# Feed-forward stage: x split into hi and lo rows and turned by transposing transfers of SyncE's queue instead of by TensorE

## The chip, the cores and the metric

The kernel runs on one core of one Trainium2 chip. The metric is the device time of one execution in microseconds. All stages of the kernel are one program, which is launched once.

## What is computed

The input is x, 8 x 1024 tokens of 512 features, float32. Every token is layer-normalised. The result is x + s * g: s is a self-attention of 16 heads with a relative bias added to the probabilities, layer-normalised again, and g is the silu of a spiking feed-forward, which is the part that the change touches.

```python
x = L0_attn_x
xn = _layernorm(x, axis=-1)
s = _L0_attn_ref(xn, Wq, Wk, Wv, bias_table, ln_gamma, ln_beta)
...
h = jnp.square(jax.nn.relu(jnp.einsum('bsd,fd->bsf', xn, W_fc)))    # 512 -> 2048
y = jnp.einsum('bsf,df->bsd', h, W_proj)                            # 2048 -> 512
...
# five steps: mem = 0.9 * mem + y - (mem > 1); spikes counted and divided by 5
g = _silu(mean_of_spikes)
x = x + s * g
```

## The kernel before

The program has three stages. `prepare_weights` loads the weights, scales them and splits each into a hi and a lo part in f16. `feed_forward` goes through the tokens in 16 chunks of 512. `attention` goes through the 8 sequences; it reads what the feed-forward left in HBM: the transposed xn (`xnT`), the membrane results (`gate`) and the rows of the bias table (`table_rows`).

A product of two float32 operands is made of three f16 products, hi x hi, hi x lo and lo x hi (`TERMS`), so each operand must stand in SBUF as a pair. For the first product (`fc`, L425 to L436) the moving operand is `xnT_part`: xn transposed, features on the partitions, in four blocks k of 128 features, with two parts, and two buffers (`par`) for odd and even chunks. For each of the 16 blocks f of hidden features `fc` runs 12 matmuls of 128x512 (4 blocks k, 3 terms) into one of two banks of `ps_fc`. ACT takes the relu, DVE squares it, ACT makes the hi part and DVE the lo part of the hidden block, and `proj` (L438 to L451) runs 12 matmuls per block f into `ps_y`, two blocks behind `fc` (`LAG`).

The order on each engine is written out by hand, slot by slot: `chunk` on each engine loops over f, and inside a slot fixed conditions on f place the work of the neighbouring chunks. During chunk c the operand of chunk c + 1 is prepared:

- SP loads x of the next chunk (`load_x`, L382) once xnT of the present one is stored;
- DVE takes the statistics in slot f = 1 (`statistics`), ACT the root in slot 2, and DVE writes the four token tiles of `xn`, float32, in slot 4 (`normalise`, L568);
- PE transposes them in slots 6, 8, 10 and 12 (`transpose`, L413 to L423): for each feature block k four transposes of 128x128 float32, one per token tile t, into a bank of `ps_t`;
- ACT copies the bank as the hi part in slots 7, 9, 11, 13 (`part_hi`, L490), and DVE subtracts for the lo part in slots 8, 10, 12, 14 (`part_lo`, L571);
- SP stores both parts to HBM (L391), loads the next x, copies a sixteenth of the bias table (L399) and stores the gate of two chunks ago (L72).

Besides, DVE runs 14 steps of the spiking recurrence per chunk (`spiking.recurrence`), one per slot from f = 3 on. Before chunk 0 the statistics, the normalising, the transposes and both parts run once with nothing beside them.

Of the kernel before, what the change touches and what calls it, by code (L numbers as in the profile page):

```python
# [15 lines left out]
ALU = mybir.AluOpType  # L16
ACT = mybir.ActivationFunctionType
F32 = mybir.dt.float32
F16 = mybir.dt.float16
# [3 lines left out]
P = 128  # L23
BANK = 512
# [16 lines left out]
def wait(eng, s, value):  # L41

    if not (isinstance(value, int) and value <= 0):
        eng.wait_ge(s, value)  # L44
# [276 lines left out]
def feed_forward(nc, d, w, spiking, NC):  # L321
# [4 lines left out]


    LAG = 2
    with ExitStack() as ctx:  # L329
        sb = lambda name, shape, dt: ctx.enter_context(nc.sbuf_tensor(name, shape, dt))  # L330
        pt = lambda name, shape, dt: ctx.enter_context(nc.psum_tensor(name, shape, dt))
# [2 lines left out]
        y_ready, lif, norm_loaded = spiking.y_ready, spiking.lif, spiking.norm_loaded  # L334
        x_in = sb("x_in", [P, 4, 512], F32)
        xn = sb("xn", [P, 4, 512], F32)
        xnT = sb("xnT_part", [P, 2, 2, EB, 512], F16)
        stats = sb("stats", [P, 4, 6], F32)
        mv = sb("mv", [P, 4, 2], F32)
# [4 lines left out]
        y = spiking.y  # L344
        ps_y = pt("ps_y", [P, 4, BANK], F32)
        ps_fc = pt("ps_fc", [P, 2, BANK], F32)
        ps_t = pt("ps_t", [P, 2, BANK], F32)

        x_loaded = sem("x_loaded")
        rows_stored = sem("rows_stored")  # L350
# [2 lines left out]
        rstd_guess = sem("rstd_guess")  # L353
        newton = sem("newton")
        xn_ready = sem("xn_ready")
        xt_ps = sem("xt_ps")
        xt_hi = sem("xt_hi")
        xt_lo = sem("xt_lo")
        xt_stored = sem("xt_stored")
        fc_done = sem("fc_done")  # L360
        relu_done = sem("relu_done")
# [7 lines left out]
        def chunks(eng, body, last):  # L369

            body(0, 0)
            body(1, 1)
            pairs = (last - 1) // 2
            for i in range(1, pairs + 1):
                body(i * 2, 0)
                body(i * 2 + 1, 1)
            for c in range(2 * pairs + 2, last + 1):
                body(c, c % 2)

        @block.sync  # L380
        def _(sp):
            def load_x(c):  # L382
                wait(sp, xn_ready, c * 4)
                sp.dma_start(x_in[:], d["x"].rearrange("(c t p) e -> c p t e", p=P, t=4)[c]).then_inc(x_loaded, 16)

            def chunk(c, par, ahead=True):

                sp.wait_ge(xt_hi, c * 4 + 4)
                sp.wait_ge(xt_lo, c * 4 + 4)
                for part in range(2):  # L390
                    sp.dma_start(d["xnT"][:, part].rearrange("c (k p) s -> c p k s", p=P)[c],  # L391
                                 xnT[:, par, part]).then_inc(xt_stored, 16)
                if ahead:
                    load_x(c + 1)


                of_chunk = lambda t: t.rearrange("(c h) p n -> c h p n", h=heads)[c]
                ext = d["table_ext"].unsqueeze(1).broadcast_to(d["table_rows"].shape)
                sp.dma_start(of_chunk(d["table_rows"]), of_chunk(ext)).then_inc(rows_stored, 16)  # L399
                if not (isinstance(c, int) and c < 2):  # L400
                    spiking.store(sp, c - 2)

            heads = d["table_ext"].shape[0] // NC
            load_x(0)
            for dst, name in ((spiking.gamma, "gamma"), (spiking.beta, "beta")):
                sp.dma_start(dst[:], bass.AP(tensor=d[name].tensor, offset=0, ap=[[0, P], [1, 512]])).then_inc(norm_loaded, 16)
            chunks(sp, chunk, NC - 2)
            chunk(NC - 1, (NC - 1) % 2, ahead=False)
            sp.wait_ge(xt_stored, 32 * NC)
            sp.wait_ge(rows_stored, 16 * NC)  # L410

        @block.tensor
        def _(pe):  # L413
            def transpose(c, k):

                if k == 0:
                    pe.wait_ge(xn_ready, c * 4 + 4)
                n = c * 4 + k
                wait(pe, xt_hi, n - 1)
                wait(pe, xt_lo, n - 1)  # L420
                for t in range(4):
                    last = nc.tensor.transpose(ps_t[:, k % 2, t * P:(t + 1) * P], xn[:, t, k * P:(k + 1) * P], ident[:])
                last.then_inc(xt_ps, 1)  # L423

            def fc(c, par, f):  # L425
                n = c * FB + f
                if f == 0:
                    pe.wait_ge(xt_lo, c * 4 + 4)
                    pe.wait_ge(xt_hi, c * 4 + 4)
                wait(pe, relu_done, n - 1)  # L430
                m = 0
                for k in range(EB):
                    for a, b in TERMS:
                        last = nc.tensor.matmul(ps_fc[:, f % 2, :], w["fc"][:, a, k, f * P:(f + 1) * P],  # L434
                                                xnT[:, par, b, k, :], start=(m == 0), stop=(m == 11))
                        m += 1  # L436
                last.then_inc(fc_done, 1)

            def proj(c, f):
                n = c * FB + f  # L440
                pe.wait_ge(lo_done, n + 1)
                pe.wait_ge(hi_done, n + 1)
                for t in range(4):
                    if f == 0:
                        wait(pe, y_ready, (c - 1) * 4 + t + 1)
                    for m, (a, b) in enumerate(TERMS):
                        last = nc.tensor.matmul(ps_y[:, t, :], hid_part[:, f % 4, a, t * P:(t + 1) * P],  # L447
                                                w["pr"][:, b, f, :], start=(f == 0 and m == 0), stop=(f == FB - 1 and m == 2))
                    if f == FB - 1:
                        last.then_inc(y_ps, 1)  # L450
                    elif t == 3:  # L451
                        last.then_inc(proj_done, 1)

            def chunk(c, par, ahead=True):
                for f in range(FB):
                    fc(c, par, f)
                    if f >= LAG:
                        proj(c, f - LAG)
                    elif not (isinstance(c, int) and c == 0):
                        proj(c - 1, FB + f - LAG)  # L460
                    if ahead and f in (6, 8, 10, 12):
                        transpose(c + 1, (f - 6) // 2)

            for k in range(EB):
                transpose(0, k)
            chunks(pe, chunk, NC - 2)
            chunk(NC - 1, (NC - 1) % 2, ahead=False)
            for f in range(FB - LAG, FB):
                proj(NC - 1, f)
# [12 lines left out]
        def _(act):  # L482
# [4 lines left out]
                act.wait_ge(var_logged, c + 1)  # L487
                nc.scalar.activation(rs[:, 2, :], rs[:, 1, :], ACT.Exp, scale=-0.5).then_inc(rstd_guess, 1)

            def part_hi(c, par, k):  # L490
                act.wait_ge(xt_ps, c * 4 + k + 1)
                if k == 0:
                    wait(act, xt_stored, (c - 1) * 32)
                nc.scalar.activation(xnT[:, par, 0, k, :], ps_t[:, k % 2, :], ACT.Copy).then_inc(xt_hi, 1)

            def hid_hi(c, f):
                n = c * FB + f
# [4 lines left out]
            def chunk(c, par, ahead=True):  # L502
                first = isinstance(c, int) and c == 0
                for f in range(FB):
                    n = c * FB + f
                    if f:
                        hid_hi(c, f - 1)
                    elif not first:
                        hid_hi(c - 1, FB - 1)
                    if f == 2 and not first:  # L510
                        copy_y(c - 1)
                    act.wait_ge(fc_done, n + 1)
                    wait(act, sq_done, n - 1)
                    nc.scalar.activation(relu[:, f % 2, :], ps_fc[:, f % 2, :], ACT.Relu).then_inc(relu_done, 1)  # L514
                    if f < 3 and not (isinstance(c, int) and c < 2):
                        spiking.sigmoid(c - 2, f)
                    if ahead and f == 2:
                        root(c + 1)
                    if ahead and f in (7, 9, 11, 13):
                        part_hi(c + 1, 1 - par, (f - 7) // 2)  # L520

            def copy_y(c):

# [4 lines left out]

            load_exp_ln_tables(nc, act)
            root(0)  # L530
            for k in range(EB):
                part_hi(0, 0, k)
            chunks(act, chunk, NC - 2)
            chunk(NC - 1, (NC - 1) % 2, ahead=False)
            hid_hi(NC - 1, FB - 1)
# [3 lines left out]
        def _(dve):  # L539
# [15 lines left out]
            def normalise(c):  # L555
# [7 lines left out]
                dve.wait_ge(newton, c * 4 + 3)  # L563
                nc.vector.tensor_tensor(rs[:, 6, :], rs[:, 5, :], rs[:, 2, :], ALU.mult).then_inc(newton, 1)
                dve.wait_ge(newton, c * 4 + 4)
                wait(dve, xt_ps, c * 4)
                for t in range(4):
                    nc.vector.tensor_scalar(xn[:, t, :], x_in[:, t, :], mv[:, t, 0:1], rs[:, 6, t:t + 1],  # L568
                                            ALU.subtract, ALU.mult).then_inc(xn_ready, 1)

            def part_lo(c, par, k):  # L571
                dve.wait_ge(xt_hi, c * 4 + k + 1)
                nc.vector.tensor_tensor(xnT[:, par, 1, k, :], ps_t[:, k % 2, :], xnT[:, par, 0, k, :],  # L573
                                        ALU.subtract).then_inc(xt_lo, 1)

            def square(c, f):
                n = c * FB + f
# [11 lines left out]
            def chunk(c, par, ahead=True):  # L589
                first = isinstance(c, int) and c == 0  # L590
                for f in range(FB):
# [10 lines left out]
                        statistics(c + 1)  # L602
                    if ahead and f == 4:
                        normalise(c + 1)
                    if ahead and f in (8, 10, 12, 14):
                        part_lo(c + 1, 1 - par, (f - 8) // 2)

            statistics(0)
            normalise(0)
            for k in range(EB):  # L610
                part_lo(0, 0, k)
            chunks(dve, chunk, NC - 2)
            chunk(NC - 1, (NC - 1) % 2, ahead=False)
            hid_lo(NC - 1, FB - 1)
# [776 lines left out]
```

## Time and profile before

| | |
|---|---|
| time, median of 3 runs | 3731.57 us (3731.06 to 3733.22) |
| the profiled execution: its own time | 3732.06 us |
| the profiled execution: its span | 3730.3 us |
| mean granted clock of TensorE | 0.979 |
| busy PE / DVE / ACT / POOL | 3529.2 / 2738.0 / 2687.1 / 1577.9 us |
| feed-forward stage: first fc matmul to about its end | 82 to 1430 us |
| DMA, mean over the span | 70 GB/s |

The span runs from the first to the last instruction; the execution's own time lies 1.8 us above it. The busy time of an engine says what share of the span it worked, as an average over the three stages, so it doesn't say who limits any one of them. The rows that the prediction rests on stand in a section below.

### The profile page before, as it was taken

What the parts mean: (1) busy time and instruction counts of PE and PEld (TensorE: products, weight loads), DVE (VectorE), ACT (ScalarE), POOL (GpSimd) and SP (SyncE); (2) the same over time, 40 slices, a digit from 0 to 9 for tenths busy, and PEclk for the clock granted to TensorE, in tenths of its full rate; (3) what the DMA queues carried; (4) which work ended last, traced back from release to release, by engine and by line L of the source; (5) the groups of instructions that cost most, each with busy time, mean ns of one, the idle gap of its engine ahead of it and who ended that gap; (6) DMA issues with size and microseconds to landing.
All of it is one profiled execution on the core that took longest, in us unless ns stands there. A gap on an engine that the chain in (4) does not pass through costs nothing.

```text
span 3730.3 us, 57349 instructions
## 1 busy us (share of the span) xinstructions
PE 3529.2 (95%) x20204; PEld 1498.2 (40%) x20204; DVE 2738.0 (73%) x4090; ACT 2687.1 (72%) x4941; POOL 1577.9 (42%) x898
## 2 busy tenths in 40 slices
PE   3999999999999996899999999999999999999985
PEld 1444444444444443343343343433433434334331
DVE  5376666666667667777877877778787787787776
ACT  4233333333433332999999999999999999999994
POOL 1000000000000000367677776776777767767766
PEclk6999999999999998999999999999999999999997
DMA  4011111111111102122232231232322322232221
GB/s 171 29 41 41 41 41 41 41 44 66 41 48 45 41 29 71 55 57 87 80 102 75 80 115 58 89 106 74 89 88 78 94 80 86 86 96 82 75 74 63
DMA packets 141421, 261.03 MB, mean 70 GB/s; under 512 B 19248, under 2 KB 52784, under 8 KB 140624
## 3 DMA queue, kind: packets, MB, share of 16 engines
q1 hardware_dynamic: 141136, 257.37, 21.9%
q8 instruction: 162, 2.65, 0.3%
q14 instruction: 123, 1.01, 0.1%
HBM read 155.77 MB, written 59.83 MB: 58 GB/s over the span
## 4 chain that ended last, share of the span: by engine, by line
ACT 38%; issue 18%; DVE 3%; PE 2%; ACTq 0%; POOL 0%; SPq 0%; DMA 0%; DVEq 0%
ACT recurrence_or_probs L1042 25%; ACT s_sb L1048 13%; PE st_ps L978 1%; PE acc L993 0%; DVE s_sb L1101 0%; ACTq L44 0%; PE s_ps L967 0%; DVE recurrence_or_probs L90 0%; PE misc L936 0%; PE misc L925 0%; DVE kst L1255 0%; DVE recurrence_or_probs L94 0%; DVE recurrence_or_probs L92 0%; DVE nat L1135 0%; DVE gate_or_tokens L1187 0%
## 5 line engine op out<-in xcount | busy, mean ns | idle before, releaser
L1101 DVE TENSOR_SCALAR_CACHE_REDUCE s_sb<-s_ps 128x1024 f32<-128x1024 f32 x1024 | 1244.6, 1222 | 424.0 <-PE s_ps L967 394.0
L1294 POOL TENSOR_TENSOR recurrence_or_probs<-recurrence_or_probs,toep 128x2048 f32<-128x2048 f32 (+3 forms) x384 | 1321.7, 3459 | 301.1 <-ACT recurrence_or_probs L1042 301.1
L1048 ACT ACTIVATE s_sb<-s_sb,nmax 128x1024 f32<-128x1024 f32 x1024 | 1270.1, 1240 | 7.2 <-DVE s_sb L1101 6.6
L1042 ACT ACTIVATE recurrence_or_probs<-st_ps 128x512 f32<-128x512 f32 x2048 | 1188.9, 678 | 16.3 <-PE st_ps L978 16.3
L978 PE MATMUL st_ps<-qst,kst 99*128 99x512 f16 x2048 | 677.7, 387 | 60.6 <-ACT recurrence_or_probs L1042 44.3
L434 PE MATMUL ps_fc<-xnT_part,w_fc 128*128 128x512 f16 x3072 | 706.1, 380 | 1.4 <-DVE xnT_part L573 1.4
L447 PE MATMUL ps_y<-w_pr,hid_part 128*128 128x512 f16 x3072 | 704.5, 379 | 0.0
L514 ACT ACTIVATE relu<-ps_fc 128x512 f32<-128x512 f32 x256 | 152.9, 597 | 733.1 <-PE ps_fc L434 733.1
L967 PE MATMUL s_ps<-kst,qst 96*128 96x512 f16 x2048 | 614.2, 381 | 8.9 <-DVE s_sb L1101 8.9
L1329 POOL MEMSET unit<- 128x16 f32 x1 | 0.1, 112 | 1408.3 <-POOLq L329 1408.3
L993 PE MATMUL acc<-recurrence_or_probs,val 128*32 128x512 f32 x4096 | 549.1, 609 | 4.6 <-POOL recurrence_or_probs L1294 4.6
L581 DVE TENSOR_TENSOR hid<-relu 128x512 f32<-128x512 f32 x256 | 177.1, 692 | 453.4 <-ACT relu L514 453.4
L978 PEld LDWEIGHTS st_ps<-qst,kst 99*128 99x128 f16 x2048 | 195.7, 98 | 707.7 <-ACT recurrence_or_probs L1042 598.9
L447 PEld LDWEIGHTS ps_y<-w_pr,hid_part 128*128 128x128 f16 x3072 | 300.6, 98 | 362.5
L434 PEld LDWEIGHTS ps_fc<-xnT_part,w_fc 128*128 128x128 f16 x3072 | 300.9, 98 | 351.8 <-issue 2.2
L1048 ACT ACTIVATION_READ_ACCUMULATOR s_sb<-s_sb,nmax 128x1 f32 x1024 | 298.4, 291 | 0.0
L500 ACT ACTIVATE hid_part<-hid 128x512 f16<-128x512 f32 x256 | 160.7, 628 | 160.8 <-DVE hid L581 160.8
L967 PEld LDWEIGHTS s_ps<-kst,qst 96*128 96x128 f16 x2048 | 199.8, 98 | 149.6 <-DVE s_sb L1101 11.2
L908 PE MATMUL misc<-w_v,xT 128*128 128x128 f16 x3072 | 194.8, 220 | 10.8 <-DVE val L1107 9.3
L925 PE MATMUL misc<-xT,w_q 128*128 128x512 f16 x768 | 190.1, 384 | 13.0 <-DVE before_key L1258 10.8
L908 PEld LDWEIGHTS misc<-w_v,xT 128*128 128x128 f16 x3072 | 184.2, 98 | 42.2 <-DVE val L1107 9.5
L925 PE MATMUL misc<-xT,w_k 128*128 128x512 f16 x768 | 188.2, 381 | 8.4 <-DVE nat L1137 6.6
(117 smaller groups left out, 2542.9 us busy)
## 6 DMA issues: line engine op xcount, KB each, us to landing
toep<-table_rows SPq DMA_DIRECT2D x32, 2048.0 KB, 8.1
qst<-nat SPq DMA_DIRECT2D x384, 64.0 KB, 2.0
kst<-nat SPq DMA_DIRECT2D x384, 64.0 KB, 2.0
x_in<-in_x SPq DMA_DIRECT2D x16, 1024.0 KB, 7.3
xnT<-xnT_part SPq DMA_DIRECT2D x32, 512.0 KB, 4.3
gate<-gate_or_tokens SPq DMA_DIRECT2D x16, 1024.0 KB, 4.3
xT<-xnT SPq DMA_DIRECT2D x32, 512.0 KB, 9.7
x_or_gate<-gate SPq DMA_DIRECT2D x64, 256.0 KB, 2.9
```

The source lines that it names most:

```text
L434: last = nc.tensor.matmul(ps_fc[:, f % 2, :], w["fc"][:, a, k, f * P:(f + 1) * P], xnT[:, par, b, k, :], start=(m == 0), stop=(m == 11))
L447: last = nc.tensor.matmul(ps_y[:, t, :], hid_part[:, f % 4, a, t * P:(t + 1) * P], w["pr"][:, b, f, :], start=(f == 0 and m == 0), stop=(f ...
L581: nc.vector.tensor_tensor(hid[:, f % 2, :], relu[:, f % 2, :], relu[:, f % 2, :], ALU.mult).then_inc(sq_done, 1)
L908: last = nc.tensor.matmul(misc[:, q * P:(q + 1) * P], xT[:, a, k, t * P:(t + 1) * P], w["v"][:, bb, k, s.next_hg * P:(s.next_hg + 1) * P], ...
L925: last = nc.tensor.matmul(misc[:], ww[:, a, k, s.ahead_hg * P:(s.ahead_hg + 1) * P], xT[:, bb, k, c * 512:(c + 1) * 512], start=(n == 0), ...
L967: last = nc.tensor.matmul(s_ps[:, i % 2, c * 512:(c + 1) * 512], qst[0:ROWS, par, j, st * P:(st + 1) * P], kst[0:ROWS, par, j, c * 512:(c ...
L978: nc.tensor.matmul(st_ps[:, j % 2, :], kst[:ROWS + SUBTRACTED, s.par, j, tb * P:(tb + 1) * P], qst[:ROWS + SUBTRACTED, s.par, j, half * 51 ...
L993: last = nc.tensor.matmul(acc[j * HD:(j + 1) * HD, :], val[:, par, tb, j * HD:(j + 1) * HD], prob[:, k % PROBS, j, :], start=(tb == 0), st ...
L1042: nc.scalar.activation(prob[:, k % PROBS, j, :], st_ps[:, j % 2, :], ACT.Exp).then_inc(p_done, 1)
L1048: nc.scalar.activation(s_sb[:, i % 4, :], s_sb[:, i % 4, :], ACT.Exp, bias=nmax[:, par, j, st:st + 1], scale=-1.0, accum_out=den[:, par, j ...
L1101: nc.vector.tensor_scalar(s_sb[:, i % 4, :], s_ps[:, i % 2, :], -1.0, None, ALU.mult, ALU.min, accum_out=nmax[:, par, j, st:st + 1]).then_ ...
L1294: nc.gpsimd.tensor_tensor(tile, tile, toep[:, par, :, at:at + width], ALU.add).then_inc(biased, 1)
```

## The change

`xn` is no longer transposed as float32. ACT writes the hi part of each token tile in its natural layout (tokens on the partitions) into the new `xn_part`, DVE the lo part beside it, and SP then issues one transposing transfer for each 128x128 block of each part: 2 parts x 4 token tiles x 4 feature blocks, 32 a chunk, from `xn_part` into the same places of `xnT_part`. The transfers of a chunk share one semaphore (`xt_turned`), and fc and the store of xnT wait until all 32 have landed. `TURNED` is its count per chunk: 32 transfers by 16.

- PE: `transpose` and the buffer `ps_t` are gone.
- ACT: `part_hi` reads `xn` from SBUF, not PSUM, one token tile at a time, in slots 5, 6, 7, 8.
- DVE: `part_lo` likewise, in slots 6, 7, 8, 9. `normalise` now waits for the parts of the chunk before, not for its transposes.
- SP: `turn(c + 1)` is queued behind the transfers of chunk c; it waits for fc of chunk c - 1 (which frees the buffer) and its stored xnT, and then for each token tile of hi, and after these of lo.
- Before chunk 0 the same happens once with nothing beside it.

```diff
+    TURNED = 2 * 4 * EB * 16
...
+        xn_part = sb("xn_part", [P, 2, 4, 512], F16)
...
-        ps_t = pt("ps_t", [P, 2, BANK], F32)
...
+            def turn(c, par):
+
+                wait(sp, fc_done, (c - 1) * FB)
+                wait(sp, xt_stored, (c - 1) * 32)
+                for part, done in ((0, xn_hi), (1, xn_lo)):
+                    for t in range(4):
+                        sp.wait_ge(done, c * 4 + t + 1)
+                        for k in range(EB):
+                            sp.dma_start(xnT[:, par, part, k, t * P:(t + 1) * P], xn_part[:, part, t, k * P:(k + 1) * P],
+                                         transpose=True).then_inc(xt_turned, 16)
+
             def chunk(c, par, ahead=True):
 
-                sp.wait_ge(xt_hi, c * 4 + 4)
-                sp.wait_ge(xt_lo, c * 4 + 4)
+                sp.wait_ge(xt_turned, (c + 1) * TURNED)
...
+                if ahead:
+                    turn(c + 1, 1 - par)
...
+            turn(0, 0)
             chunks(sp, chunk, NC - 2)
...
-            def transpose(c, k):
-
-                if k == 0:
-                    pe.wait_ge(xn_ready, c * 4 + 4)
-                n = c * 4 + k
-                wait(pe, xt_hi, n - 1)
-                wait(pe, xt_lo, n - 1)
-                for t in range(4):
-                    last = nc.tensor.transpose(ps_t[:, k % 2, t * P:(t + 1) * P], xn[:, t, k * P:(k + 1) * P], ident[:])
-                last.then_inc(xt_ps, 1)
-
             def fc(c, par, f):
                 n = c * FB + f
                 if f == 0:
-                    pe.wait_ge(xt_lo, c * 4 + 4)
-                    pe.wait_ge(xt_hi, c * 4 + 4)
+                    pe.wait_ge(xt_turned, (c + 1) * TURNED)
...
-                    if ahead and f in (6, 8, 10, 12):
-                        transpose(c + 1, (f - 6) // 2)
-
-            for k in range(EB):
-                transpose(0, k)
...
-            def part_hi(c, par, k):
-                act.wait_ge(xt_ps, c * 4 + k + 1)
-                if k == 0:
-                    wait(act, xt_stored, (c - 1) * 32)
-                nc.scalar.activation(xnT[:, par, 0, k, :], ps_t[:, k % 2, :], ACT.Copy).then_inc(xt_hi, 1)
+            def part_hi(c, t):
+                act.wait_ge(xn_ready, c * 4 + t + 1)
+                if t == 0:
+                    wait(act, xt_turned, c * TURNED)
+                nc.scalar.activation(xn_part[:, 0, t, :], xn[:, t, :], ACT.Copy).then_inc(xn_hi, 1)
...
-                    if ahead and f in (7, 9, 11, 13):
-                        part_hi(c + 1, 1 - par, (f - 7) // 2)
+                    if ahead and f in (5, 6, 7, 8):
+                        part_hi(c + 1, f - 5)
...
-                wait(dve, xt_ps, c * 4)
+                wait(dve, xn_lo, c * 4)
+                wait(dve, xn_hi, c * 4)
...
-            def part_lo(c, par, k):
-                dve.wait_ge(xt_hi, c * 4 + k + 1)
-                nc.vector.tensor_tensor(xnT[:, par, 1, k, :], ps_t[:, k % 2, :], xnT[:, par, 0, k, :],
-                                        ALU.subtract).then_inc(xt_lo, 1)
+            def part_lo(c, t):
+                dve.wait_ge(xn_hi, c * 4 + t + 1)
+                if t == 0:
+                    wait(dve, xt_turned, c * TURNED)
+                nc.vector.tensor_tensor(xn_part[:, 1, t, :], xn[:, t, :], xn_part[:, 0, t, :], ALU.subtract).then_inc(xn_lo, 1)
...
-                    if ahead and f in (8, 10, 12, 14):
-                        part_lo(c + 1, 1 - par, (f - 8) // 2)
+                    if ahead and f in (6, 7, 8, 9):
+                        part_lo(c + 1, f - 6)
```

How the rows of two queues move. PE in chunk 0, from slot 5 on, before (`ps_t` is the bank of the transposes, `ps_fc` that of fc, `ps_y` that of proj):

```order
L434 MATMUL ps_fc<-xnT_part,w_fc 128x512 x12
L447 MATMUL ps_y<-w_pr,hid_part 128x512 x12
L434 MATMUL ps_fc<-xnT_part,w_fc 128x512 x12
L447 MATMUL ps_y<-w_pr,hid_part 128x512 x12
L422 MATMUL ps_t<-ident,xn 128x128 x4
L434 MATMUL ps_fc<-xnT_part,w_fc 128x512 x12
L447 MATMUL ps_y<-w_pr,hid_part 128x512 x12
```

and of the change, from the start of the stage:

```order
L426 UNCONDITIONAL_BRANCH
L436 MATMUL ps_fc<-xnT_part,w_fc 128x512 x36
L449 MATMUL ps_y<-w_pr,hid_part 128x512 x12
L436 MATMUL ps_fc<-xnT_part,w_fc 128x512 x12
L449 MATMUL ps_y<-w_pr,hid_part 128x512 x12
```

The transposes in slots 6, 8, 10 and 12 are gone, and so are the 16 ahead of the first fc; nothing else on PE moves.

SP from the start of the stage to the end of chunk 1, before:

```order
L384 DMA x_in<-in_x 128x4x512
L406 DMA gamma_row<-in_gamma 128x512
L406 DMA beta_row<-in_beta 128x512
L391 DMA xnT<-xnT_part 128x4x512 x2
L384 DMA x_in<-in_x 128x4x512
L399 DMA table_rows<-table_ext 128x1x1151
L391 DMA xnT<-xnT_part 128x4x512 x2
L384 DMA x_in<-in_x 128x4x512
L399 DMA table_rows<-table_ext 128x1x1151
```

and of the change:

```order
L385 DMA x_in<-in_x 128x4x512
L419 DMA gamma_row<-in_gamma 128x512
L419 DMA beta_row<-in_beta 128x512
L395 DMA_TRANSPOSE xnT_part<-xn_part 128x128 x32
L402 DMA xnT<-xnT_part 128x4x512 x2
L385 DMA x_in<-in_x 128x4x512
L410 DMA table_rows<-table_ext 128x1x1151
L395 DMA_TRANSPOSE xnT_part<-xn_part 128x128 x32
L402 DMA xnT<-xnT_part 128x4x512 x2
L385 DMA x_in<-in_x 128x4x512
L410 DMA table_rows<-table_ext 128x1x1151
```

Thirty-two transposing transfers stand ahead of each pair of stores; from chunk 2 on the gate's store stands ahead of them too.

## Rows read from the trace of the kernel before

**Rows 1.** The page, part 2: busy tenths in 40 slices of 93.3 us.

```profile
PE   3999999999999996899999999999999999999985
...
DVE  5376666666667667777877877778787787787776
```

**Rows 2.** Table of stretches, with its columns: chunk 3, and the stage.

```profile
core 0: us, PE busy (x) PEld busy (x) DVE busy (x) ACT busy (x) POOL busy (x), PEclk, DMA share, GB/s
...
332.37:416.99 84.62, 84.62 (x401) 39.43 (x400) 58.19 (x69) 29.21 (x45) 0.00 (x0) 1.00 0.13 45
82.01:1430.00 1347.99, 1347.99 (x6357) 627.04 (x6358) 888.45 (x1049) 452.50 (x704) 0.00 (x0) 1.00 0.13 43
```

**Rows 3.** Waits of PE from 80 to 1430 us: in total, times, longest.

```profile
PE ps_fc L434 <- DVE xnT_part L573: 1.4, 1, 1.4
```

**Rows 4.** Timeline of PE in chunk 3: start, us, instructions.

```profile
368.63 0.60 PE L422 MATMUL ps_t<-ident,xn 128*128 128x128 f32 x4
369.06 2.75 PE L434 MATMUL ps_fc<-xnT_part,w_fc 128*128 128x512 f16 x12
...
374.24 1.03 PE L434 MATMUL ps_fc<-xnT_part,w_fc 128*128 128x512 f16 x4
```

**Rows 5.** Groups by line, 96 to 1420 us: busy, mean ns, idle before.

```profile
L500 ACT ACTIVATE hid_part<-hid 128x512 f16<-128x512 f32 x251 | 157.5, 628 | 157.6 <-DVE hid L581 157.6
...
L573 DVE TENSOR_TENSOR xnT_part<-ps_t,xnT_part 128x512 f16<-128x512 f32 x60 | 41.0, 684 | 0.0
...
L494 ACT ACTIVATE xnT_part<-ps_t 128x512 f16<-128x512 f32 x60 | 35.5, 591 | 0.0
...
L568 DVE TENSOR_SCALAR xn<-x_in,mv,rs 128x512 f32<-128x512 f32 x60 | 28.7, 542 | 0.5
```

**Rows 6.** Timeline of chunk 3, slots 1 to 5.

```profile
342.18 2.47 DVE L545 BATCH_NORM_STATS2 stats<-x_in 128x6 f32<-128x512 f32 x4
...
354.85 0.37 SPq L72 DMA_DIRECT2D gate<-gate_or_tokens  x1
...
361.06 0.60 ACT L514 ACTIVATE relu<-ps_fc 128x512 f32<-128x512 f32 x1 [2.57 <-PE ps_fc L434]
...
361.33 1.92 DVE L568 TENSOR_SCALAR xn<-x_in,mv,rs 128x512 f32<-128x512 f32 x4
```

**Rows 7.** SP's transfers by line, min/median/max: issue in ns, landing in us.

```profile
L391 SPq DMA_DIRECT2D xnT<-xnT_part x32: 359/438/1932, 82.0 to 1345.5; - x32
...
L384 SPq DMA_DIRECT2D x_in<-in_x x16: 389/1047/1061, 64.1 to 1261.4; - x16
DMA to landing us min/median/max: 5.5/7.3/8.5
...
L399 SPq DMA_DIRECT2D table_rows<-table_ext x16: 1037/1304/1325, 84.1 to 1346.1; - x16
...
L853 SPq DMA_DIRECT2D qst<-nat x384: 521/591/1717, 1469.6 to 3582.1; - x192
...
DMA to landing us min/median/max: 1.9/2.0/4.1
```

**Rows 8.** Waits of SP from 60 to 1430 us.

```profile
SPq L389 <- DVE xnT_part L573: 938.8, 16, 83.4
```

**Rows 9.** Timeline of the start of the stage.

```profile
74.06 1.92 DVE L568 TENSOR_SCALAR xn<-x_in,mv,rs 128x512 f32<-128x512 f32 x4
...
76.03 1.97 PE L422 MATMUL ps_t<-ident,xn 128*128 128x128 f32 x8 [25.44 <-DVE xn L568]
...
82.01 9.59 PE L434 MATMUL ps_fc<-xnT_part,w_fc 128*128 128x512 f16 x36 [1.42 <-DVE xnT_part L573]
...
91.44 2.75 PE L447 MATMUL ps_y<-w_pr,hid_part 128*128 128x512 f16 x12
```

**Rows 10.** Table of stretches (columns as in 2): PE's clock at the start.

```profile
76.03:82.01 5.98, 3.91 (x17) 3.01 (x17) 2.77 (x4) 2.39 (x4) 0.00 (x0) 0.50 0.00 0
82.01:85.40 3.39, 3.39 (x9) 1.18 (x10) 0.00 (x0) 0.00 (x0) 0.00 (x0) 0.50 0.73 240
```

More of the change, by code:

```diff
@@ L355, in feed_forward @@
         xn_ready = sem("xn_ready")
-        xt_ps = sem("xt_ps")
-        xt_hi = sem("xt_hi")
-        xt_lo = sem("xt_lo")
+        xn_hi = sem("xn_hi")
+        xn_lo = sem("xn_lo")
+        xt_turned = sem("xt_turned")
         xt_stored = sem("xt_stored")
@@ L530, in _ @@
             root(0)
-            for k in range(EB):
-                part_hi(0, 0, k)
+            for t in range(4):
+                part_hi(0, t)
             chunks(act, chunk, NC - 2)
@@ L604, in chunk @@
                         normalise(c + 1)
-                    if ahead and f in (8, 10, 12, 14):
-                        part_lo(c + 1, 1 - par, (f - 8) // 2)
+                    if ahead and f in (6, 7, 8, 9):
+                        part_lo(c + 1, f - 6)
             statistics(0)
             normalise(0)
-            for k in range(EB):
-                part_lo(0, 0, k)
+            for t in range(4):
+                part_lo(0, t)
             chunks(dve, chunk, NC - 2)
```

## The prediction

> **What bounds the kernel now.** I read the profile from the outside in. The 40 slices come first [rows 1]: the feed-forward stage fills the second to the fifteenth, with PE at 9 tenths and DVE, the next, at 7 or less. The table of stretches then gives one chunk in the middle of the stage, chunk 3, from its first matmul to that of chunk 4: 84.62 us, of which PE is busy 84.62, DVE 58.19 and ACT 29.21, at a granted clock of 1.00; over the whole stage PE is busy 1347.99 of 1347.99 us [rows 2]. The waits of PE in the stage hold one entry, 1.4 us before the first chunk [rows 3]. So here an instruction taken off PE shortens the stage by its own time, and work for DVE, ACT or SP costs nothing until PE waits for it. The attention stage behind keeps its instructions and its inputs; I let it shift as a whole and count nothing in it.
>
> **Removed from PE.** The timeline of PE [rows 4] shows one slot with transposes: four of them start at 368.63 and the matmuls behind them at 369.06, so they cost 0.43 us; the next set of fc matmuls starts at 374.24, which makes a slot without transposes 5.18 us. Sixteen such slots are 82.88, and the chunk takes 84.62, so four sets cost 1.74 us a chunk. Fifteen chunks (0 to 14) carry them: 15 x 1.74 = **-26.1 us**. The transposes of chunk 0 stand before the first fc matmul and belong to the start, below.
>
> **Moved on ACT and DVE.** The count stays at four and four a chunk. A hi part written from SBUF should cost what its like costs now, 628 ns (L500) for 591 (L494); a lo part, 684 ns now with an operand in PSUM (L573), I leave as it is [rows 5]. DVE would have 24.69 us a chunk free, so this I cost at nothing: what hides it is PE's 82.88 us, and if that cover were gone it would be the 4 x 0.04 us on ACT. They also come earlier. In chunk 3 relu of f = 5 starts at 361.06 and ends at 361.66, and normalise starts its four xn tiles at 361.33 [rows 6]; the first tile is done some 0.54 us later [rows 5], at 361.87, so ACT waits 0.2 us for it, and the first hi part is ready at about 362.50, **30.1 us** into the chunk. The next three follow one slot apart (f = 6, 7, 8), the last at about 45.5 us, and the lo parts one slot behind (f = 6 to 9), the last at about 54. PE needs relu of f only for fc of f + 2, so 0.2 us on ACT reach nobody.
>
> **Added on SP.** Each chunk issues 32 transfers of 128x128 f16, 32 KB each; call the time from one to the next T, and the landing of the last 2.0 us after its issue (what the 64 KB transfers from SBUF to SBUF take now, median [rows 7]). No row shows a transposing transfer, so T is bounded. From below, by the shortest issue of a plain one, 0.36 us (the minimum of L391). From above, by transfers that don't overlap at all, each issued when the last has landed: 2.0 us. Between them stand the plain issues of SP [rows 7]: 0.44 for a 512 KB store, 0.59 for the 64 KB copies in SBUF, of which 24 follow one another at that pace, and 1.30 for the 575 KB table copy. The copies in SBUF are nearest in place and size, but a transpose must take its source rows apart into pieces far smaller than theirs, so I go by the dearest single issue, **T = 1.30**, and keep 0.36 and 2.0 as ends.
>
> What the trace shows of transposes is PE's price, 0.43 us for four of fp32. The Trainium skill ("VectorE: DVE Perf Modes", The three transpose paths) gives 1309 ns for a 128x128 bf16 transpose by DMA against 390 ns by TensorE, which speaks against this change; put in place of T it would give the same sum within 0.3 us. No row here tests it.
>
> Within a chunk the queue needs 32 x 1.30 + 2.0 = 43.6 us after the first hi part, so the next chunk's operand is complete 73.7 us in, 9 us before PE wants it at 82.88; counted from the last hi part, 16 lo transfers and up to 4 hi ones end at 45.5 + 20 x 1.30 + 2.0 = 73.5, the same. Hidden, then, and **0 us**. The limit is T = (82.88 - 30.1 - 2.0)/32 = 1.59. What queues behind them on SP is the store of xnT, the load of x for the chunk after (issue to landing 7.3 us, wanted 9.8 us into the chunk, at 342.18 [rows 6]) and the table copy. SP now waits for its next chunk for 938.8 us in the stage [rows 8], and the gate's store of chunk 3 is issued at 354.85 [rows 6], before the first hi part, so none of them comes later than today.
>
> **The start of the stage** is not hidden: PE has nothing to do before chunk 0 is transposed. Now [rows 9]: the first xn tile is begun at 74.06, PE transposes from 76.03, and fc starts at 82.01. With the change: first tile 74.60, first hi part 75.23, the other parts faster than the queue takes them, 32 x 1.30 = 41.6, landing 2.0: fc starts at 118.8, **+36.8 us**. (At T = 0.36 it would be 88.8, +6.8; at 2.0, 141.2, +59.2.)
>
> **The clock.** PE is granted 0.50 (the level of 1.2 GHz) while it transposes and in the first 3.4 us of fc, then 1.00 [rows 2, 10]; a matmul takes 0.43 us there against 0.216 (12 in 2.59) at full clock, and the 36 matmuls before 91.44 took 9.43 us for 7.78, a loss of 1.65. Now no transposes run ahead. If fc still runs slow for only 3.4 us, nothing changes; if 6.0 us more are slow, 3.0 us more are lost. I take **+1.5**.
>
> **The sum**: -26.1 + 36.8 + 0 + 1.5 = **+12.2 us** on the profiled execution's own 3732.06 us: 3744.3. The median of the runs is 0.5 us lower, which gives **3744 us**, +0.33%. About 0.2%, 7.5 us, is what a measurement of this kernel can tell from no change. In T the sum is 32 T - 29.4: zero at T = 0.92, -7.5 at 0.68, +7.5 at 1.15.
>
> **The rivals.**
> *Cheap transfers, faster.* If a transpose goes out like the plain 64 KB copies, T = 0.59, the start costs +14.1 and the sum is -26.1 + 14.1 + 1.5 = -10.5: 3721 us. It decides below T = 0.92. For it: 24 such copies really follow at 0.59, and 32 KB is half their size. The Trainium skill ("Advanced Engine Details and Errata", X-Bar Transpose (TRN2)) says that transposing DMAs are as fast as regular ones; by that rule this case is the outcome. Against it: the longer issues of 1.05 to 1.30 that SP shows in this very stage, and the finer pieces. At the lower end, T = 0.36, it gives -17.9 or, with no loss of clock, -19.4: 3712 us.
> *The queue becomes the bound, much slower.* Above T = 1.59, SP sets the pace: a chunk then lasts 30.1 + 32 T + 2.0. At T = 2.0 that is 96.1, 13.2 more than 82.88, 15 times 198, with the start at +59.2: 198 + 59.2 - 26.1 + 1.5 = +233: 3964 us. PE would show a wait before each fc of f = 0. For it: a landing of 2.0 us if the transposes exclude one another; against: plain transfers overlap.
> *The transposes were free.* Were PE's 0.43 us only time that something else would take, the 26.1 would not come back: 3744 + 26 = 3770 us. Rows 2 to 4 speak against it, as the slots differ by just this time.
>
> **How the numbers follow.** The forecast's case (T from 0.92 to 1.59, from 0 to +21 us, 3732 to 3753) gets 0.40; cheap transfers 0.35; the queue as bound 0.22; the free transposes 0.03. Faster by over 0.2% is the cheap case below T = 0.68: 0.27. Within 0.2% are T from 0.68 to 1.15: 0.08 of the cheap case and 0.17 of the forecast's, 0.25. Slower is the rest, 0.23 + 0.22 + 0.03 = 0.48. The range runs from 3714, T just over 0.36, to 3964, where a tenth is left above for a queue slower still.
>
> **What would show it.** In the changed profile: no ps_t rows, fc and proj sets 2.59 us apart throughout and a chunk of 82.9 us; 512 transposing issues, whose spacing is T; fc of chunk 0 at about 119 us; no wait of PE between chunks; the attention stage as long as before. A first fc before 106 us, or any wait of PE at each chunk's start, makes the forecast wrong, the one towards faster, the other towards much slower.

## The result, and the profile after

| | before | changed |
|---|---|---|
| median of 12 runs | 3732.07 us (3730.85 to 3733.75) | 3739.88 us (3738.16 to 3741.79) |
| ratio | | 1.0021, 95% interval 1.0012 to 1.0030 |
| span of the profiled execution | 3730.3 us | 3737.6 us |
| mean granted clock | 0.979 | 0.978 |

The change makes the kernel 7.8 us slower. 3744 us was forecast, +0.33%, in a range from 3714 to 3964; the measured +0.21% (0.12 to 0.30) is clear of zero, and lies at the 0.2% that the forecast took as the bound of no change.

From the page of the changed kernel: slices, PE's group of fc, and the new transfers with their time to landing:

```profile
PE   2799999999999996899999999999999999999985
...
PEclk7899999999999998999999999999999999999998
...
L436 PE MATMUL ps_fc<-xnT_part,w_fc 128*128 128x512 f16 x3072 | 707.0, 380 | 66.2 <-DMA xnT_part<-xn_part 66.2
...
xnT_part<-xn_part SPq DMA_TRANSPOSE x512, 2.4
```

Against [rows 1], PE's second slice has fallen from 9 to 7 tenths; the group of fc carries one idle time of 66.2 us ahead of it, released by a DMA, where the wait for DVE in [rows 3] was 1.4. (PE waits from the stage's beginning, so only a part of the 66.2 is new.)

**The start.** The timeline of the changed kernel, which answers to [rows 9]:

```profile
73.33 1.92 DVE L567 TENSOR_SCALAR xn<-x_in,mv,rs 128x512 f32<-128x512 f32 x4
73.91 2.19 ACT L492 ACTIVATE xn_part<-xn 128x512 f16<-128x512 f32 x4 [1.41 <-DVE xn L567]
74.56 40.70 SPq L395 DMA_TRANSPOSE xnT_part<-xn_part  x32
75.16 2.49 DVE L574 TENSOR_TENSOR xn_part<-xn,xn_part 128x512 f16<-128x512 f32 x4
116.45 0.94 SPq L402 DMA_DIRECT2D xnT<-xnT_part  x2
...
116.48 8.88 PE L436 MATMUL ps_fc<-xnT_part,w_fc 128*128 128x512 f16 x29 [66.17 <-DMA xnT_part<-xn_part]
```

ACT and DVE have all eight parts ready by 77.7 us, and then there is only the queue: 32 transfers in 40.70 us, T = 1.27 us. The first fc matmul moves from 82.01 to 116.48, **+34.5 us**.

**A chunk.** The table of stretches (its columns first) over one chunk's length, the timeline of PE where chunk 3 begins, and that of SP in chunk 3:

```profile
core 0: us, PE busy (x) PEld busy (x) DVE busy (x) ACT busy (x) POOL busy (x), PEclk, DMA share, GB/s
...
357.23:440.11 82.88, 82.88 (x386) 37.54 (x385) 58.19 (x69) 29.45 (x45) 0.00 (x0) 1.00 0.19 57
```

```profile
357.23 2.75 PE L436 MATMUL ps_fc<-xnT_part,w_fc 128*128 128x512 f16 x12
359.82 2.75 PE L449 MATMUL ps_y<-w_pr,hid_part 128*128 128x512 f16 x12
362.41 0.81 PE L436 MATMUL ps_fc<-xnT_part,w_fc 128*128 128x512 f16 x3
```

```profile
384.89 0.36 SPq L72 DMA_DIRECT2D gate<-gate_or_tokens  x1
392.67 42.65 SPq L395 DMA_TRANSPOSE xnT_part<-xn_part  x32
436.53 0.93 SPq L402 DMA_DIRECT2D xnT<-xnT_part  x2
```

The 82.88 us run from the last set of fc in chunk 2 (357.23) to that in chunk 3; PE is busy in all of it, with no set of transposes between fc and proj. Against 84.62 in [rows 2] that is 1.74 less. Chunk 3 begins at 362.41, one slot of 5.18 later: the first transfer goes out 30.3 us into the chunk, and the stores, which wait for all 32, at 74.1 us. PE wants the operand at 82.9, 8.8 us later. This is the slowest of the fifteen chunks: in the trace the others have their stores between 71.0 and 74.0 us.

**The account**, from the two traces: +34.5 at the start; -26.1 for fifteen chunks; +0.8 for the clock. These are +9.2 us, and the last matmul of fc starts at 1437.0 instead of 1428.0, +9.0. From there to the end of the span it is 2300.6 us instead of 2302.3, -1.7, which gives the spans' +7.3. Over the traces of all nine kernels of this case, in which the instructions of that part are the same, it lies between 2300.4 and 2306.2 us, so 1.7 is no more than one execution differs from another.

The clock's part, in the table of stretches of the changed kernel, beside [rows 10]:

```profile
116.48:121.54 5.06, 5.05 (x13) 1.80 (x14) 0.00 (x0) 0.00 (x0) 0.00 (x0) 0.51 0.81 252
121.54:125.00 3.46, 3.46 (x18) 1.57 (x17) 0.73 (x2) 1.82 (x3) 0.00 (x0) 1.00 1.03 394
```

fc runs at the level of 1.2 GHz for 5.06 us instead of 3.39. Some four matmuls more at 0.43 instead of 0.216 us are the 0.8 us. That this comes of the change is not shown. Before, 6 us of transposes ran ahead of fc, now it follows on idle time; but of the experiments below no_turn, with the transposes ahead, takes longer for the first 36 matmuls of fc than start_only, with idle time ahead, and hybrid, with transposes again, takes least. From the timelines of hybrid, no_turn and start_only:

```profile
81.65 9.46 PE L457 MATMUL ps_fc<-xnT_part,w_fc 128*128 128x512 f16 x36 [1.41 <-DVE xnT_part L601]
...
81.62 10.64 PE L457 MATMUL ps_fc<-xnT_part,w_fc 128*128 128x512 f16 x36 [1.42 <-DVE xnT_part L601]
...
116.76 10.15 PE L452 MATMUL ps_fc<-xnT_part,w_fc 128*128 128x512 f16 x36 [66.69 <-DMA xnT_part<-xn_part]
```

So the 0.8 may be a difference between two executions.

### The profile page after: what moved, and what is told of

The parts are those of the page before. It is cut to its first block, busy times and chain, and to the rows that moved or that the text cites. A ratio compares the mean times of both kernels' runs of the same rounds, so it can differ in the third digit from the quotient of the medians.

```text
span 3737.6 us, 57300 instructions
## 1 busy us (share of the span) xinstructions
PE 3495.5 (94%) x19948; PEld 1465.9 (39%) x19948; DVE 2734.4 (73%) x4090; ACT 2688.5 (72%) x4941; POOL 1576.4 (42%) x898
## 4 chain that ended last, share of the span: by engine, by line
ACT 38%; issue 18%; DVE 3%; PE 1%; POOL 1%; ACTq 0%; SPq 0%; DMA 0%; DVEq 0%; POOLq 0%
ACT recurrence_or_probs L1042 24%; ACT s_sb L1048 13%; POOL recurrence_or_probs L1294 1%; DVE s_sb L1101 0%; ACTq L44 0%; PE st_ps L978 0%; PE s_ps L967 0%; PE acc L993 0%; DVE recurrence_or_probs L90 0%; DVE kst L1255 0%; PE misc L925 0%; DVE recurrence_or_probs L94 0%; DVE recurrence_or_probs L92 0%; DVE nat L1135 0%; DVE gate_or_tokens L1187 0%
## 5 line engine op out<-in xcount | busy, mean ns | idle before, releaser
L436 PE MATMUL ps_fc<-xnT_part,w_fc 128*128 128x512 f16 x3072 | 707.0, 380 | 66.2 <-DMA xnT_part<-xn_part 66.2
L908 PE MATMUL misc<-w_v,xT 128*128 128x128 f16 x3072 | 194.9, 221 | 10.8 <-DVE val L1107 9.3
L925 PE MATMUL misc<-xT,w_q 128*128 128x512 f16 x768 | 189.9, 384 | 13.0 <-DVE before_key L1258 10.8
```

The costliest lines, as they stand in the source:

```text
L908: last = nc.tensor.matmul(misc[:, q * P:(q + 1) * P], xT[:, a, k, t * P:(t + 1) * P], w["v"][:, bb, k, s.next_hg * P:(s.next_hg + 1) * P], ...
L925: last = nc.tensor.matmul(misc[:], ww[:, a, k, s.ahead_hg * P:(s.ahead_hg + 1) * P], xT[:, bb, k, c * 512:(c + 1) * 512], start=(n == 0), ...
```

## The experiments

The theory is the forecast's, with the sizes of the trace: PE gives back 1.74 us in each of 15 chunks, the transfers cost nothing inside a chunk, and the 32 of chunk 0 stand exposed. The rivals are that the transfers also cost something inside the chunks or behind them, and that the queue is about to become the bound. hybrid, start_only, no_turn and halves ran beside the kernel before at 3733.29 us, extra8 and extra16 at 3730.93, large at 3733.74.

**hybrid: TensorE for chunk 0, transfers for the others.** `transpose` comes back, and as `first_hi` and `first_lo` the old `part_hi` and `part_lo`, for chunk 0 alone:

```diff
-            turn(0, 0)
...
+            for k in range(EB):
+                transpose(k)
             chunks(pe, chunk, NC - 2)
...
-            for t in range(4):
-                part_hi(0, t)
+            for k in range(EB):
+                first_hi(k)
```

> Chunk 0 is transposed by TensorE as before the change, chunks 1 to 15 by SyncE's transposing transfers as in the change. Theory (the change saves 1.74 us on TensorE in each of 15 chunks and pays for it once, by the 32 transfers that stand exposed before chunk 0): the start costs nothing, so the time is 3732 - 26 = about 3706 us, the first fc matmul stands at about 82 us, chunks last 82.9 us. Rival (the transfers themselves slow the chunks or the attention behind them): it stays above 3715 us.

Measured: 3705.17 us (3704.07 to 3706.65), ratio to before 0.9926, 0.9914 to 0.9939. The first fc matmul is at 81.7 us. Chunk 3 begins at 326.64 and chunk 4 at 409.52, 82.88 us later, and PE is busy throughout. Two lines of hybrid's timeline, and a stretch of that length from its table, columns as above:

```profile
326.64 2.75 PE L457 MATMUL ps_fc<-xnT_part,w_fc 128*128 128x512 f16 x12
...
409.52 2.75 PE L457 MATMUL ps_fc<-xnT_part,w_fc 128*128 128x512 f16 x12
```

```profile
326.00:408.90 82.90, 82.90 (x386) 37.57 (x385) 58.21 (x69) 29.45 (x46) 0.00 (x0) 1.00 0.19 57
```

The whole loss of the change is its start. This version beats both kernels, by 28 us and by 35 us.

**start_only: transfers for chunk 0, TensorE for the others.** The other half of the change, built from the kernel before.

```diff
+                for part, done in ((0, xn_hi), (1, xn_lo)):
+                    for t in range(4):
+                        sp.wait_ge(done, t + 1)
+                        for k in range(EB):
+                            sp.dma_start(xnT[:, 0, part, k, t * P:(t + 1) * P], xn_part[:, part, t, k * P:(k + 1) * P],
+                                         transpose=True).then_inc(xt_turned, 16)
...
-            for k in range(EB):
-                transpose(0, k)
```

> Chunk 0 is turned by 32 transfers of SyncE, chunks 1 to 15 by TensorE as before the change. Theory: only the exposed start is paid, 34.5 us by the trace of the changed kernel plus some 0.8 us of slow clock: about 3767 us, with chunks of 84.6 us. Rival (part of the start is made good later): under 3755 us.

Measured: 3767.58 us (3767.22 to 3771.26), ratio 1.0093, 1.0078 to 1.0109; 34.3 us over the kernel before. Nothing of the start is made good later. The halves add up: +34.3 here and -28.1 in hybrid are +6.2, and the whole change measured +7.8.

**no_turn: no transfers after chunk 2.** From hybrid. The kernel leaves out the transposing of chunks 3 to 15, whose products use the operands of chunks 1 and 2; the instructions of PE, DVE and ACT stay.

```diff
-                if ahead:
+                if c < 2:
                     turn(c + 1, 1 - par)
```

> As the run with a TensorE start, but the 32 transfers are issued for chunks 1 and 2 only; left out is the transposing of chunks 3 to 15, whose products then use the operands of chunks 1 and 2. ACT and DVE still make the parts. Theory (the queue has room, the transfers cost nothing inside a chunk): the same time as that run, about 3706 us, within 2 us. Rival (32 transfers a chunk disturb TensorE or the other transfers): faster by over 5 us than that run.

Measured: 3705.82 us (3704.60 to 3706.24), within 0.7 us of hybrid; in both traces each of the chunks 1 to 14 lasts 82.88 us. So 416 transposing transfers beside the work of PE, DVE and ACT, and beside the plain transfers of the same queue, cost nothing that can be measured. The rival of a cost inside the chunks falls.

**halves: what T is a price of.** In chunk 0 alone each block goes as two transfers of 64 tokens.

```diff
                         for k in range(EB):
-                            sp.dma_start(xnT[:, par, part, k, t * P:(t + 1) * P], xn_part[:, part, t, k * P:(k + 1) * P],
-                                         transpose=True).then_inc(xt_turned, 16)
+                            pieces = 2 if c == 0 else 1
+                            rows = P // pieces
+                            for h in range(pieces):
+                                sp.dma_start(xnT[:, par, part, k, t * P + h * rows:t * P + (h + 1) * rows],
+                                             xn_part[h * rows:(h + 1) * rows, part, t, k * P:(k + 1) * P],
+                                             transpose=True).then_inc(xt_turned, 16)
```

> The changed kernel, but in chunk 0 alone each 128x128 block is turned by two transfers of 64 tokens, 64 in all. If the 1.27 us from one transfer to the next is a price per transfer, the first fc matmul moves from 116.5 to about 157 us (+41) and the time to about 3781 us. If it is a price per byte or piece, the spacing falls to about 0.64 us and both stay (116.5 us, 3740 us).

Measured in a single execution: 3780.73 us. The timeline of this kernel:

```profile
74.76 81.45 SPq L398 DMA_TRANSPOSE xnT_part<-xn_part  x64
157.40 0.94 SPq L406 DMA_DIRECT2D xnT<-xnT_part  x2
...
157.43 10.56 PE L440 MATMUL ps_fc<-xnT_part,w_fc 128*128 128x512 f16 x36 [106.96 <-DMA xnT_part<-xn_part]
```

64 transfers in 81.45 us: again 1.27 us each, at half the size. From 128x128 downwards the price is one per transfer.

**large: the same question upwards.** In chunk 0 alone the parts go to HBM as rows and come back in 8 transfers of 512x128.

```diff
+                if c == 0:
+                    for part, done in ((0, xn_hi), (1, xn_lo)):
+                        sp.wait_ge(done, 4)
+                        sp.dma_start(d["xn_rows"][part].rearrange("(t p) e -> p t e", p=P), xn_part[:, part]).then_inc(rows_out, 16)
+                    for part in range(2):
+                        if part == 0:
+                            sp.wait_ge(rows_out, 32)
+                        for k in range(EB):
+                            sp.dma_start(xnT[:, par, part, k, :], d["xn_rows"][part, :, k * P:(k + 1) * P],
+                                         transpose=True).then_inc(xt_turned, 16)
+                    return
```

> The changed kernel, but for chunk 0 alone both parts are stored to HBM as rows (two transfers, landing some 4.4 us after issue) and come back by 8 transposing transfers of 512x128 instead of 32 of 128x128. If a transfer has a price of 1.27 us whatever its size (as the run with halves shows downwards), the first fc matmul stands at about 78 + 4.4 + 8 x 1.27 + 2.4 = 95 us and the time at about 3718 us. If above 128x128 the price grows with size (4 x 1.27 us each), it stands at about 125 us, 3748 us.

Measured: 3718.36 us (3717.42 to 3720.62), ratio 0.9955, 0.9938 to 0.9973. The timeline:

```profile
76.23 1.95 SPq L395 DMA_DIRECT2D xn_rows<-xn_part  x2
80.77 10.35 SPq L400 DMA_TRANSPOSE xnT_part<-xn_rows  x8
92.59 0.93 SPq L414 DMA_DIRECT2D xnT<-xnT_part  x2
92.62 7.62 PE L448 MATMUL ps_fc<-xnT_part,w_fc 128*128 128x512 f16 x23 [42.27 <-DMA xnT_part<-xn_rows]
```

The 8 take 1.29 us each with four times the bytes. They also read from HBM and not from SBUF, so the place is not kept apart from the size; no run tries a larger block from SBUF. Even with a way through HBM the start is 24 us shorter than in the changed kernel, and this version too is faster than before.

**extra8 and extra16: where the queue becomes the bound.** From hybrid, with `MORE` = 8 or 16 transfers added to each chunk's 32.

```diff
+                for i in range(MORE):
+                    sp.dma_start(spare[:, i, :], xn_part[:, 1, i % 4, i // 4 * P:(i // 4 + 1) * P],
+                                 transpose=True).then_inc(xt_turned, 16)
```

> The kernel with a TensorE start for chunk 0, with 8 more transposing transfers a chunk, 40 in all, into a tile that nobody reads. Queue theory: a chunk needs 30.1 + 40 x 1.27 + 1.2 = 82.1 us before the next operand is complete, just under the 82.9 us that TensorE works, so nothing changes: about 3706 us, no wait at a chunk's start or one under 1 us. Rival (transfers cost time from the first on, by contention): 8 x 15 = 120 more transfers cost something even here, at least 5 us.

Measured: 3717.12 us (3716.55 to 3719.84), ratio 0.9962, 0.9947 to 0.9977. That is 12 us over hybrid (14 when each is compared with the kernel before beside it), where none was expected and the rival had at least 5. The trace decides between them. The waits of PE, and SP's timeline in chunk 4, which begins at 412.45:

```profile
PE ps_fc L462 <- DMA spare<-xn_part: 10.6, 13, 1.6
```

```profile
412.43 0.93 SPq L415 DMA_DIRECT2D xnT<-xnT_part  x2
...
442.74 41.52 SPq L401 DMA_TRANSPOSE xnT_part<-xn_part  x32
484.30 10.16 SPq L404 DMA_TRANSPOSE spare<-xn_part  x8
495.61 0.93 SPq L415 DMA_DIRECT2D xnT<-xnT_part  x2
```

PE waits 13 times, 10.6 us in all, at the chunks' starts, and for the last of the transfers: the 40 take from 442.74 to 494.46, 51.7 us or 1.29 each. With the first one 30.3 us into the chunk and the landing behind the last, that makes 83.2 us (412.43 to 495.61) instead of the expected 82.1, just over the 82.9 of PE. So the queue theory holds, and my placing of its edge was 1.1 us off in this chunk and up to 1.4 more in others: over the fifteen chunks the mean time from one transfer to the next lies between 1.29 and 1.33 us.

The issues themselves show why it is longer here than the 1.27 of the start. Nearly all take 1.23 us and follow at 1.27, but one or two a chunk take up to 2.3 us (in the changed kernel 23 of the 480 inside chunks take over 1.4, none of the 32 ahead of them). What lengthens these few no view shows. Beside other work the transfers thus cost the queue something, but not PE: between its waits each chunk keeps its 82.88 us, and the last fc matmul starts 13.1 us later than in hybrid, which the waits account for.

> The same with 16 more transfers a chunk, 48 in all. Queue theory: 30.1 + 48 x 1.27 + 1.2 = 92.3 us a chunk, 9.4 more than 82.9, in 15 chunks 141 us: about 3847 us, up to 3880 if the clock of TensorE falls at each wait; TensorE waits 9.4 us for the transfers before fc of each chunk. Rival (transfers overlap further when more are queued, so that the issue is not the limit): under 3760 us.

Measured: 3898.60 us (3895.75 to 3902.59), ratio 1.0449, 1.0432 to 1.0467. That is 193 us over hybrid (196 when each is compared with the kernel before beside it), above the 141 to 174 expected. The waits of PE, the timeline of PE at one chunk's start, and the granted clock there (the column behind POOL's):

```profile
PE ps_fc L462 <- DMA spare<-xn_part: 161.8, 15, 11.3
```

```profile
541.60 2.75 PE L475 MATMUL ps_y<-w_pr,hid_part 128*128 128x512 f16 x12
554.76 4.75 PE L462 MATMUL ps_fc<-xnT_part,w_fc 128*128 128x512 f16 x12 [10.41 <-DMA spare<-xn_part]
559.35 2.75 PE L475 MATMUL ps_y<-w_pr,hid_part 128*128 128x512 f16 x12
```

```profile
555.00:559.40 4.40, 4.40 (x13) 1.61 (x12) 0.00 (x0) 0.00 (x0) 0.00 (x0) 0.57 0.86 257
```

Fifteen waits of 10.8 us are 161.8. After the one shown the granted clock is 0.57, and the twelve matmuls of fc take 4.59 us (554.76 to 559.35) instead of 2.59, 2.0 us lost. Over the fifteen the loss is 1.4 to 2.3 us, 27 in all. Both are 189 of the 191.5 us by which the last fc matmul starts later than in hybrid. The slow start comes back in the queue too, since it puts off the slot in which the next first hi part is made: the first transfer of that chunk goes out at 491.58, 32.2 us after the last stores at 459.41, not 30.3.

## Why the prediction was right

- **PE's saving**: 84.62 to 82.88 us a chunk, 26.1 us in all, as read from the slots of [rows 4]. Hybrid, which has only this, gained 28.1; in the traces its last fc matmul starts 26.7 us earlier than before. The other 1.4 are within what the executions differ by, for the kernel before ran at 3733.29 us beside it and at 3732.07 over the twelve runs.
- **ACT and DVE** cost nothing, since each chunk lasts the 82.88 us of PE's instructions. The new hi part takes 622 ns, median (628 were assumed), the lo part 685 (684), and the first transfer of a chunk goes out at 30.3 us (30.1).
- **T** was a choice, not a reading: 1.30 us by the dearest issue of a plain transfer, with 0.36 and 2.0 as ends. Measured 1.27 at the start, and 1.28 to 1.34 on the mean of a chunk, by the few long issues. That the value was so close owes something to luck: the reason given, finer pieces, is not what makes the price, as halves and large show. The Trainium skill's 1309 ns ("VectorE: DVE Perf Modes", The three transpose paths) is near the 1.27 us that separates two transfers here, and not near the 2.4 us from issue to landing.
- **Hidden in a chunk**: complete 74.1 us in (73.7 forecast), and 8.8 us of room (9). no_turn shows the cost to be nothing. extra8 and extra16 show that the room is real; it ends about where the sum has it, at a mean of 1.59 us for each of 32, which is 50.8 us of queue, while the 51.7 us of extra8 are just too many.
- **The start**: +34.5 for the forecast's +36.8. The queue took 41.9 us (74.56 to 116.45) for the 43.6 of the sum. T was 0.03 us less, which makes 1.0 over 32 transfers; the sum had laid the landing behind the last transfer's issue though it counts from that issue's start, 1.3 us too much; and the landing took 2.4 us instead of 2.0. And x itself came 0.7 us sooner in this execution.
- **The clock**: +0.8, between the bounds of 0 and 3.0, for the 1.5 taken. As no_turn loses as much with the transposes ahead, it is open whether the term exists at all.
- **The sum** came to 12.2 and the runs show 7.8. Of the 4.4 between them 2.3 are the start, 0.7 the clock, and the rest, 1.4, is within the scatter of the last stage.

Of the rivals, cheap transfers (T = 0.59, 3721 us) fell because a transposing transfer takes twice the time of a plain copy of 64 KB. (The 0.59 us is the issue alone; in the trace of before the 24 copies follow one another at 0.63, which would have put this rival's outcome at 3722.) The rule that it is as fast as a regular one (the Trainium skill, "Advanced Engine Details and Errata", X-Bar Transpose (TRN2)) does not hold here at 32 KB, and the measurement decides: 32 KB in 1.27 us are 26 GB/s, the plain copies' 64 KB in 0.63 us are 104, and large moves four times the 32 KB at the same pace. The queue as bound needed T over 1.59; extra16 reaches the same state by more transfers, and its price is above what the rival's formula gives, since that left out the clock's loss of about 2 us at each wait. The free transposes fell with the chunk's 82.88 us and with hybrid.

## What to carry to other kernels

A transfer that replaces work of the bounding engine is judged at two places: inside the loop, where one asks whether the queue is through before the engine wants its operand, and before the first pass, where nothing hides it and its whole length counts. Here 1.74 us were won fifteen times and 34.5 lost once, so the first pass should keep the fast way, as hybrid does. Where a queue pays per transfer, as this one does for the sizes tried, count transfers rather than bytes.

## What the runs showed of the hardware

- A transposing transfer on SP's queue takes 1.23 us of issue (1.26 in large) and 1.27 to 1.30 us from one to the next, for 64x128 and 128x128 elements of two bytes out of SBUF and 512x128 out of HBM alike. One or two issues in each chunk of 32 take up to 2.3 us. The 16 DMA engines have room meanwhile: their share is 12.5% while the 128x128 transfers of chunk 0 go out one after another. The DMA view of the changed kernel from 76 to 114 us (queue: packets, MB, share of the 16 engines; then issues, and us to landing):

```profile
q1 hardware_dynamic: 4676, 0.96, 12.5%
...
xnT_part<-xn_part SPq DMA_TRANSPOSE x30, 2.4
```

- These are 4676 packets for 30 transfers, some 156 each, and by the same view all of them under 512 bytes. What SP does in its 1.23 us no view shows, and I didn't try whether another engine's queue is quicker.
- A wait of PE of 11 us costs more than 11 us: the clock is granted at 0.57 behind the one shown of extra16, and the next twelve matmuls lose 2.0 us (1.8 on the mean of the fifteen). The waits of up to 1.6 us in extra8 lose nothing behind them.
